# A shorter parameter chain, ten groups turned ahead of the convolution, and small loads on another queue

**Profiler page.** One profiled execution on the slowest core, in us unless ns is written; L12 is line 12 of the kernel. 1 busy time (PEld: TensorE's weight loads), 2 busy tenths in 40 slices (PEclk: granted clock), 3 DMA queues, 4 the chain that ended last, 5 costly groups with the idle time before them and its releaser, 6 DMA issues.

```text
span 1184.3 us, 15015 instructions
## 1 busy us (share of the span) xinstructions
PE 1155.2 (98%) x5562; PEld 952.6 (80%) x5562; DVE 891.4 (75%) x964; ACT 848.6 (72%) x1396; POOL 221.0 (19%) x136
## 2 busy tenths in 40 slices
PE   5899999999999999999999999999999999999996
PEld 4899998788788878878878878888888888888883
DVE  6698854777777777777777898887777777777775
ACT  6533212888788788788878797778788788788773
POOL 0022000211332332121121241211211211211213
PEclk9899999999999999999999999999999999999999
DMA  8587868531464366434443775555434434444514
GB/s 296 159 267 247 286 200 266 145 81 54 116 162 114 108 163 158 130 100 107 107 107 95 239 206 153 163 177 143 107 103 111 107 103 111 107 101 113 151 48 166
DMA packets 66975, 173.94 MB, mean 147 GB/s; under 512 B 11654, under 2 KB 17222, under 8 KB 66902
## 3 DMA queue, kind: packets, MB, share of 16 engines
q1 hardware_dynamic: 66870, 172.95, 50.8%
q0 software_dynamic: 32, 0.03, 0.0%
HBM read 159.94 MB, written 15.83 MB: 148 GB/s over the span
## 4 chain that ended last, share of the span: by engine, by line
PE 92%; SPq 3%; DVE 2%; DMA 1%; issue 1%; POOL 0%; ACT 0%; DVEq 0%; POOLq 0%
PE pair L1211 27%; PE pair L1232 26%; PE pair L1252 26%; PE pair L1166 10%; DMA toep<-kernel_padded 1%; SPq L352 1%; DMA kernel_padded<-k_sb 0%; PE pair L1146 0%; POOL o L591 0%; DVE arg L746 0%; DVE y_nat L881 0%; PE pair L1281 0%; PE pair L1314 0%; SPq L377 0%; DVE turns L841 0%
## 5 line engine op out<-in xcount | busy, mean ns | idle before, releaser
L985 DVE SCALAR_TENSOR_TENSOR acc<-pair,s_down,acc 128x1024 f32<-128x1024 f32 x328 | 420.5, 1283 | 197.8 <-PE pair L1252 197.4
L667 ACT ACTIVATE pair<-pair,ratio 128x512 f32<-128x512 f32 x616 | 381.7, 665 | 100.5 <-PE pair L1211 100.2
L686 ACT ACTIVATE pair<-pair,ratio 128x512 f32<-128x512 f32 x581 | 360.2, 659 | 122.0 <-PE pair L1232 121.9
L1211 PE MATMUL pair<-high,wg 128*128 128x512 f32 x704 | 278.8, 396 | 0.0
L1211 PE MATMUL pair<-low,wg 128*128 128x512 f32 x704 | 276.5, 393 | 0.0
L1232 PE MATMUL pair<-high,wu 128*128 128x512 f32 x672 | 267.7, 398 | 0.4 <-DVE sil L963 0.4
L1252 PE MATMUL pair<-mid_h,wd 128*128 128x512 f32 x688 | 267.7, 391 | 0.0
L1252 PE MATMUL pair<-mid_l,wd 128*128 128x512 f32 x672 | 264.7, 394 | 0.0
L1232 PE MATMUL pair<-low,wu 128*128 128x512 f32 x672 | 263.2, 392 | 0.0
L543 POOL CAST mid_h<-sil 128x1024 fp32r<-128x1024 f32 (+1 forms) x43 | 45.1, 1049 | 695.7 <-DVE sil L963 685.0
L1211 PEld LDWEIGHTS pair<-high,wg 128*128 128x128 f32 x704 | 132.1, 188 | 31.7 <-ACT pair L667 1.1
(11 more groups left out here) (157 smaller groups left out, 598.8 us busy)
## 6 DMA issues: line engine op xcount, KB each, us to landing
q_in<-rows_backwards SPq DMA_DIRECT2D x86, 512.0 KB, 4.6
z_in<-zeros_plus_one SPq DMA_DIRECT2D x130, 256.0 KB, 4.7
toep<-kernel_padded SPq DMA_DIRECT2D x64, 512.0 KB, 6.7
q_in<-_L_ffn_down_qweight_dram SPq DMA_DIRECT2D x42, 512.0 KB, 4.8
u_all<-in_x_dram SPq DMA_DIRECT2D x16, 512.0 KB, 10.0
x_fin<-in_x_dram SPq DMA_DIRECT2D x12, 512.0 KB, 8.3
out_dram<-x_fin SPq DMA_DIRECT2D x12, 512.0 KB, 5.3
high_parts<-staged SPq DMA_DIRECT2D x8, 512.0 KB, 3.0
```

The lines of the kernel that those rows point to most:

```text
L667: act.activation(gate_ps[:, tb, :], gate_ps[:, tb, :], ACT.Copy, scale=ratio[:, 0, G * t + g:G * t + g + 1]).then_inc(gate_scaled, 1)
L686: act.activation(up_ps(tau)[:, tb, :], up_ps(tau)[:, tb, :], ACT.Copy, scale=ratio[:, 1, G * t + g:G * t + g + 1]).then_inc(up_scaled, 1)
L985: dve.scalar_tensor_tensor(out=acc[:, hid, :], in0=ps, scalar=scale, in1=acc[:, hid, :], op0=ALU.mult, op1=ALU.add).then_inc(down_taken, 1)
L1211: mm = pe.matmul(gate_ps[:, tb, :], w["g"][tau % 2][:, g, :], rows[:, g, 512 * tb:512 * tb + 512], start=g == 0 and part == 0, stop=part = ...
```

**Old kernel.**

| | before |
|---|---|
| time, median of 3 | 1186.89 us (1185.52 to 1187.82) |
| profiled execution | 1186.11 us, span 1184.3 us |
| TensorE busy | 1155.2 us, 98% of the span |
| VectorE, ScalarE busy | 891.4 us, 848.6 us |
| first matmul of the convolution | at 37.79 us |
| first matmul of the feed-forward | at 198.70 us |
| granted TensorE clock, mean | 0.992 |
| moved by the DMA engines | 173.94 MB, mean 147 GB/s |

**Reference program.**

```python
# kernel of the convolution
dt = exp(log_dt)                                   # [64]
A  = -exp(log_A_real) + 1j * A_imag                # [64, 64]
Cs = (C_re + 1j * C_im) * (exp(A * dt) - 1) / A
K  = 2 * real(einsum('hn,hnl->hl', Cs, exp(A * dt * arange(1024))))
y  = causal_conv(x * mask, K) + x * mask * D       # through an FFT
y  = y * mask
# feed-forward, 1024 -> 2752 -> 1024, weights q * s - (z + 1) * s in groups of 128
gate, up = y @ Wg, y @ Wu
out = x + float16((gate * sigmoid(gate) * up) @ Wd)
```

**Modification.** The exponential and sine arguments of the parameters take fewer instructions on VectorE: the cosine's argument comes from the sine's, one form of `exp - 1` is corrected by a clipped difference, and `C * conj(A) / |A|^2` is formed before the sines are known, with three products on GpSimd. ScalarE copies two of the four parameters. The tiles of the kernels alternate between two halves. Ten groups of `x` (before: thirteen) are turned ahead of the convolution, in four banks of PSUM (before: two), and six inside it. Some first loads and the loads of scales, zeros and shifts go from SyncE's queue to ScalarE's, the latter during the convolution; two loads of `x` come behind the first Toeplitz loads.

```diff
+HEAD_TURNS = 10
+def place_of(c):
+    return (0, 4, 8)[c] if c < 3 else 8 * ((c + 1) % 2), CHUNKS[c][1]
...
-        turn_ps = bank[0:2]
+        turn_ps = bank[0:2] + bank[4:6]
+        def turned_in(g, k):
+            return turn_ps[(2 * g + k) % 4 if g < HEAD_TURNS else k]
...
         def _(sp):
-            sp.dma_start(logs[:, 0:1], log_dt.rearrange("(h o) -> h o", o=1)).then_inc(logs_in, 16)
             sp.dma_start(logs[:, 1:1 + NS], log_A).then_inc(logs_in, 16)
             sp.dma_start(ai_in[:], A_imag).then_inc(ai_loaded, 16)
+            sp.dma_start(c_in[:], C).then_inc(c_loaded, 16)
             sp.dma_start(tab[:], ctab).then_inc(tab_in, 16)
-            sp.dma_start(x_in(0), x_rows(0)).then_inc(x_loaded[0], 16)
-            sp.dma_start(ident[:], ident_in).then_inc(ident_in_sb, 16)
-            sp.dma_start(x_in(1), x_rows(1)).then_inc(x_loaded[1], 16)
-            sp.dma_start(c_in[:], C).then_inc(c_loaded, 16)
-            sp.dma_start(x_in(2), x_rows(2)).then_inc(x_loaded[2], 16)
+            for g in range(3, 6):
+                sp.dma_start(x_in(g), x_rows(g)).then_inc(x_loaded[g], 16)
             sp.wait_ge(d_clear, 1)
...
-            for g in range(3, NG):
+            for g in range(6, 14):
                 sp.dma_start(x_in(g), x_rows(g)).then_inc(x_loaded[g], 16)
...
-            sp.dma_start(shifts[:], stab).then_inc(shifts_in, 16)
-            load_rows()
             store_kernels(0)
             load_toeplitz(0)
             store_kernels(1)
             load_toeplitz(1)
+            for g in range(14, NG):
+                sp.dma_start(x_in(g), x_rows(g)).then_inc(x_loaded[g], 16)
...
-                if g < 8:
-                    for r in (2 * g, 2 * g + 1):
+                if 1 <= g < 9:
+                    for r in (2 * g - 2, 2 * g - 1):
                         turn_rows(r)
...
+            pool.wait_ge(ai_loaded, 16)
+            pool.wait_ge(c_loaded, 16)
+            for to, a, b in ((norm, ai_in[:], ai_in[:]), (w_re, c_in[:, :, 1], ai_in[:]), (w_im, c_in[:, :, 0], ai_in[:])):
+                pool.tensor_tensor(to[:], a, b, ALU.mult).then_inc(products_ready, 1)
...
         def _(act):
+            act.dma_start(logs[:, 0:1], log_dt.rearrange("(h o) -> h o", o=1)).then_inc(logs_in, 16)
+            act.dma_start(ident[:], ident_in).then_inc(ident_in_sb, 16)
+            for g in range(3):
+                act.dma_start(x_in(g), x_rows(g)).then_inc(x_loaded[g], 16)
...
+            act.wait_ge(are_ready, 1)
+            act.activation(exp_are[:], are[:], ACT.Exp).then_inc(first_done, 1)
             act.wait_ge(ident_in_sb, 16)
+            act.activation(warm[:], ident[:, 0:1], ACT.Sin)
+            act.wait_ge(aim_ready, 1)
+            for n in range(2):
+                act.copy(par_h[:, 0, n, :], are[:]).then_inc(par_ready, 1)
+                act.copy(par_h[:, 1, n, :], aim[:]).then_inc(par_ready, 1)
+            act.wait_ge(first_args, 1)
+            act.activation(sn[:], arg_s[:], ACT.Sin).then_inc(first_done, 1)
+            act.wait_ge(first_args, 2)
+            act.wait_ge(tab_in, 16)
+            act.activation(cs[:], arg_c[:], ACT.Sin, bias=tab[0:H, C_NHPI:C_NHPI + 1]).then_inc(first_done, 1)
+            take_rows(0, 3)
+            sizes(1, 0, 8)
+            act.activation(warm[:], ident[:, 0:1], ACT.Sin)
+            take_rows(3, 4)
+            angles(0)
+            take_rows(4, 8)
+            angles(1)
+            take_rows(8, HEAD_TURNS)
+            sizes(2, *place_of(2))
+            angles(2)
...
             for g in range(NG):
-                if g < 3:
-                    take_turned(13 + g)
+                if HEAD_TURNS + g < NG:
+                    take_rows(HEAD_TURNS + g, HEAD_TURNS + g + 1)
...
+                if g == 0:
+                    act.wait_ge(rows_clear, 2)
+                if g < 2:
+                    load_scale_rows(g, (gs, us)[g])
+                    load_zero_rows(g, (gz, uz)[g])
+                if g == 2:
+                    load_down_rows()
+                    act.dma_start(shifts[:], stab).then_inc(shifts_in, 16)
+                if g == 4:
+                    act.copy(ident16[:], ident[:]).then_inc(ident16_ready, 1)
...
             dve.wait_ge(tab_in, 16)
-            arguments(0)
-            combine(0)
+            exp_sizes(0, 0, 8)
+            turn_angles(0)
+            reduce_angles(0)
             dve.wait_ge(lens_in, 16)
             do(dve.tensor_copy(lens[:], lens_i[:]))
+            combine(0)
+            turn_angles(1)
+            dve.wait_ge(d_loaded, 16)
+            take_kernel(0)
+            reduce_angles(1)
             for c in range(KT):
                 dve.tensor_scalar(mask_t[:, c, :], lens[:], col(C_LCOL + c), None, ALU.is_gt)
-            dve.wait_ge(d_loaded, 16)
-            take_kernel(0)
-            arguments(1)
             combine(1)
+            exp_sizes(8, 8, 8)
+            turn_angles(2)
             take_kernel(1)
-            arguments(2)
+            reduce_angles(2)
             combine(2)
...
+                pe.wait_ge(x_loaded[g], 16)
                 for k in range(2):
-                    if g:
-                        pe.wait_ge(u_all_ready, 2 * g + k - 1)
+                    n = 2 * g + k
+                    if n >= 4:
+                        pe.wait_ge(u_all_ready, n - 3 if g < HEAD_TURNS else n - 1)
...
-            for g in range(6):
+            for g in range(3):
                 turn(g)
             pe.wait_ge(par_ready, 8)
...
-            for g in range(6, 10):
+            for g in range(3, 6):
                 turn(g)
...
-                    if g < 2 and hh == 1:
-                        multiply_kernel(1 + g)
+                    if g == 1 and hh == 1:
+                        multiply_kernel(2)
...
             multiply_kernel(0)
-            for g in range(10, 13):
+            for g in range(6, HEAD_TURNS):
                 turn(g)
+            multiply_kernel(1)
             for hc in range(NG // 4):
                 for q in range(4):
                     convolve(hc, q)
-                    if 4 * hc + q < 3:
-                        turn(13 + q)
-                    if 4 * hc + q == 5:
+                    if HEAD_TURNS + 4 * hc + q < NG:
+                        turn(HEAD_TURNS + 4 * hc + q)
+                    if 4 * hc + q == 6:
                         turn_scales()
```

More of the change, by code:

```diff
@@ L211, in build_program @@
                 dt, eA = exps[:, 0:1], exps[:, 1:1 + NS]
-                (are, are_arg, aim, exp_are, half_aim, arg_s, arg_c, sn, cs, em1, t1, t2, t3, zr, zi, inv) = (
-                    sbe(n, [H, NS]) for n in ("are", "are_arg", "aim", "exp_are", "half_aim", "arg_s", "arg_c", "sn",
-                                              "cs", "em1", "t1", "t2", "t3", "zr", "zi", "inv"))
+                (are, aim, exp_are, half_aim, arg_s, arg_c, sn, cs, em1, far, t1, t2, t3, zr, p1, p2, p3, p4, inv, norm, w_re,
+                 w_im) = (sbe(n, [H, NS]) for n in (
+                     "are", "aim", "exp_are", "half_aim", "arg_s", "arg_c", "sn", "cs", "em1", "far", "t1", "t2", "t3",
+                     "zr", "p1", "p2", "p3", "p4", "inv", "norm", "w_re", "w_im"))
+                v1, v2 = power[:, 0:NS], logs[:, 0:NS]
             y_nat = sbo("y_nat", [P, 2, KT, P])
@@ L256, in build_program @@
         dve_step = sem("dve_step")
-        f_args, f_done = sem("f_args"), sem("f_done")
+        are_ready, aim_ready = sem("are_ready"), sem("aim_ready")
+        first_args, first_done = sem("first_args"), sem("first_done")
+        products_ready = sem("products_ready")
+        sizes_ready, sizes_done = sem("sizes_ready"), sem("sizes_done")
+        angles_ready, angles_done = sem("angles_ready"), sem("angles_done")
         par_ready, par_turned = sem("par_ready"), sem("par_turned")
@@ new lines, in _, with sizes, angles @@
+            act.dma_start(ident[:], ident_in).then_inc(ident_in_sb, 16)
+            for g in range(3):
+                act.dma_start(x_in(g), x_rows(g)).then_inc(x_loaded[g], 16)
+            def sizes(v, at, n):
+                act.wait_ge(sizes_ready, v)
+                act.activation(size[:, at:at + n], size[:, at:at + n], ACT.Exp).then_inc(sizes_done, 1)
+            def angles(c):
+                at, n = place_of(c)
+                act.wait_ge(angles_ready, c + 1)
+                act.activation(arg[:, at:at + n], arg[:, at:at + n], ACT.Sin).then_inc(angles_done, 1)
+                act.activation(cosine[:, at:at + n], cosine[:, at:at + n], ACT.Sin, bias=tab[:, C_NHPI:C_NHPI + 1]
+                               ).then_inc(angles_done, 1)
@@ new lines, in take_turned, with take_rows @@
+            def take_turned(g, k):
+                act.wait_ge(u_turned, 2 * g + k + 1)
+                act.copy(u_all[:, g, 4 * k:4 * k + 4, :].rearrange("p c (h b) -> p c h b", h=HG),
+                         turned_in(g, k).rearrange("p (c b h) -> p c h b", c=4, h=HG)).then_inc(u_all_ready, 1)
+            def take_rows(g0, g1):
```

(128 more changed lines are left out.)

87 lines of the change are left out of this document (7 added, 80 removed).

**Forecast.** The parameter chain was taken to bound the kernel ahead of the convolution, TensorE once it runs. Terms of -6.5 (earlier start), +2.7 (turns) and -0.6 (multiplication) gave -4.4 us, so 1182.5 us, range 1178.8 to 1186.2.

**After the run.** About level: a run takes 0.46% less time than it did.

The changed kernel takes 1179.7 us (median of 9 runs, 1178.57 to 1182.99), the kernel before 1185.52 us in the same comparison: a ratio of 0.9954, 95% interval 0.9942 to 0.9967, 5.8 us by the medians. The profiled execution took 1178.57 us, the fastest of the nine, with a span of 1176.8 us; so the two traces stand 7.5 us apart where the medians stand 5.8 apart. The feed-forward's start is read here from TensorE's timeline, which has it at 198.54 before where the chain of waits has 198.70.

What follows compares the result with a forecast made beforehand.

Steps and rivals of the forecast that it cites:

- forecast sum: Whole kernel: -6.5 us from the earlier first matmul, +2.7 for turns, -0.6 for a kernel multiplication, together -4.4 us.
- SyncE's queue holds the first store, worth 1.7 us: Before the convolution: the first kernels' store waits, kernels ready, while SyncE issues small loads; moving these is worth 1.7 us.
- The parameters near 15 us, the first kernels at 23 to 24, the sine table loaded in time: VectorE's chain before the convolution: turned parameters near 15 us, not 19.48; first kernels near 23 to 24, not 29.5.
- The store meets a full queue and lands near 27, the first matmul near 31: Convolution's start: x loads occupy the engines until about 25 us; store landed near 27, first matmul near 31, 6.5 earlier.
- A similarly slow start of the convolution: Convolution's first 16 matmuls: 4.69 us before, expected similarly slow after the change.
- Three turns more inside the convolution, 2.7 us: Inside the convolution: three more groups of x turned there, 0.91 us each, giving back 2.7 us.
- One kernel multiplication left it, 0.58 us: Inside the convolution: one kernel multiplication of 0.58 us leaves it, counted as -0.6 us.
- ScalarE has slack for the small loads: ScalarE's queue: small loads cost it some microseconds of issue, where it has slack.

**Why the prediction was right, and where it missed.**

The prediction was 1182.5 us, a gain of 4.4 us, within 1178.8 to 1186.2; measured were 1179.7 and 5.8 us. The direction and the place were right, by single traces: the convolution's first matmul moved from 37.79 to 29.69 us, 8.1 us earlier, and the feed-forward from 198.54 to 190.49, with 986 us behind it in both traces. The number came nearer than its working: by the traces the start of the feed-forward gained 8 us, near twice the forecast sum, because two terms were missed in the same direction, 1.6 us of start and 2.4 of clock. That the medians show 5.8 and the time stayed within the range is in part luck.

**The main cause.** The convolution starts earlier, by 8.1 us in the traces, and TensorE no longer waits 3.31 us for its first tile, so that the first 64 matmuls take 9.38 us at full clock instead of 11.81. The part tried alone that does most of this is the move of sixteen loads of scales and zeros and one of shifts out of SyncE's queue, where they stood ahead of the store of the first kernels. Moved alone in the kernel before, they gave a ratio of 0.9973 (0.9954 to 0.9992), 3.2 us, the clock's part of it included; put back into the changed kernel, the ratio went from 0.9954 (0.9942 to 0.9967) back to 0.9977 (0.9958 to 0.9996), intervals that overlap a little. The shorter parameter chain alone gave 1.0001 (0.9983 to 1.0019).

How much of the loads' worth is the earlier start and how much the clock was not separated. Where the loads stayed in place and 24 useless transposes filled TensorE's idle time ahead of the convolution, the ratio was 0.9977 (0.9962 to 0.9993), as good as moving the loads. Over all executions the mean granted clock was 0.9923 to 0.9931 in the kernels whose traces show 3 to 4 us of idle time there (the one before, that with the chain alone, and the changed one with the loads put back), and 0.9947 to 0.9961 in the others (the changed kernel has 0.9956). So the clock can be the larger part of what the loads cost; this is argued from the means.

In single traces the start came 2.9 us earlier by moving the loads (37.79 to 34.90), then 3.0 by the new order with the old chain (to 31.93), then 2.2 by the chain (to 29.69). Steps of this size are not sure to a microsecond or two: with the transposes added, which begin after the store, the old order started the convolution at 36.17. The new order is several things (first loads on two queues, turns in four banks, the sine table loaded ahead, masks behind the first kernels), which were neither tried without the loads' move nor separated, so its rank beside the loads is not shown; turning thirteen groups ahead in place of ten gave 0.9937 (0.9916 to 0.9958), so ten as such are not the reason.

Step by step:

- *SyncE's queue holds the first store, worth 1.7 us.* Right for the profiled execution, where the store went at 31.29 and the kernels were ready at 29.54, but the hold is not steady: with the transposes added, the queue was through at 29.20, ahead of the kernels at 29.42. What goes with the small loads in all four traces that have them ahead of the store, and what the prediction left out, is a slower landing: 2.40 to 3.37 us, against 1.47 to 1.90 in the four without. With the loads alone moved, the store went 2.02 us earlier, landed in 1.60 us instead of 2.46, and the start moved by 2.89. With them put back into the changed kernel the store took 3.37 us to land instead of 1.49. That its data came behind theirs is argued; no trace tells them apart. The Trainium skill, "DMA: Bandwidth & Descriptors", section "Queues, rings and completion order", says that each DMA engine takes the descriptors of a ring in their order; these landing times agree with it.
- *The parameters near 15 us, the first kernels at 23 to 24, the sine table loaded in time.* Right: the copy of the parameters went from 19.48 to 15.43 and the first kernels from 29.39 to 23.55, and VectorE's wait for the first sines fell from 2.05 to 0.78 us.
- *The store meets a full queue and lands near 27, the first matmul near 31.* This step failed. The loads of `x` began on two queues and moved 388 GB/s from 10 to 20 us; they were nearly through by 24 (share 0.78 from 20 to 24), the store landed at 25.28, and the first matmul came at 29.69. Nor did the Toeplitz load set the start any more: its first tile, issued at 25.28, took 4.0 us and was there near 29.3, while the second kernels came from VectorE at 29.27 and their multiplication, now ahead of the convolution, ran from 29.32.
- *A similarly slow start of the convolution, so nothing in the sum for the clock.* This failed too, and it is the largest error of the sum. Before, TensorE was idle for 3.31 us ahead of the first matmul and the first 64 matmuls took 11.81 us; after, it came straight from the second kernel multiplication, and they took 9.38 at full clock. That this is a part of its own was shown by filling the idle time of the kernel before with 24 useless transposes: the first 64 took 9.55 us, the mean granted clock of all executions rose from 0.9931 to 0.9961, and the ratio was 0.9977 (0.9962 to 0.9993), 2.7 us, though in that trace the start itself also came 1.6 us earlier. Two other traces show the low clock behind an idle TensorE: 0.50, the level of 1.2 GHz, from 32 to 36 us behind 3.08 us of idle (the loads put back into the changed kernel) and from 36 to 40 us behind 4.06 us (the chain alone). The Trainium skill, "TensorE: Matmul & The Clock Gate", section "What's actually happening", says that the array's clock follows how busy it has lately been, at 1.2 or 2.4 GHz; these rows agree.
- *Three turns more inside the convolution, 2.7 us.* Right: 0.91 us each on the chain of waits. One kernel multiplication left it, 0.58 us.
- *ScalarE has slack for the small loads.* Right in the trace: TensorE's waits inside the convolution are all for Toeplitz tiles, 1.7 us, none for ScalarE.

With the measured terms the sum is -8.10 (start) + 2.73 (turns) - 0.58 (multiplication) - 2.43 (clock) + 0.41 (a new wait for the third group's Toeplitz tile) = -7.97 us; the feed-forward starts 8.05 earlier. The profiled executions differ by 7.5, as the feed-forward is 0.5 longer after. The medians give 5.8, because the profiled execution after, the fastest of its nine, lies 1.1 below its median and the one before 0.6 above.

So in the traces the change gives 8.1 us by the earlier start and 2.4 by the clock, and takes 2.7 back by three more turns inside the convolution.

What stays open: the share of the clock in the loads' worth, the parts of the new order, and the time that the shorter chain is worth within the changed kernel. With the old chain put back the start came 2.24 us later, but the ratio was 0.9956 (0.9938 to 0.9974) beside 0.9954 (0.9942 to 0.9967).

**What to carry to other kernels.**

A small store that starts a long stage has two conditions, its data and its place in the queue; find both times in the trace, since shortening the one that is not last gives little (a ratio of 1.0001 for the shorter chain alone), and loads that are not needed yet can cost it issue time and landing time. Look at the queue in more than one execution, as its own time varies (13.1 to 14.7 us for the same 17 loads). When the start of a TensorE stage moves, look at what TensorE does in the microseconds ahead of it and price the first matmuls at the clock that this leaves, because a wait removed there can pay twice. Work that is moved off the head of a stage must be charged where it lands (0.91 us a turn here).

**What was not expected of the hardware.**

- The idle time alone does not tell the clock behind it. Inside the convolution of the kernel with thirteen groups turned ahead, 1.46 us of idle were followed by a clock of 0.59 from 100 to 104 us, and 16 matmuls took 4.16 us that take 2.49 at full clock. In the changed kernel 1.25 us of idle ahead of 172.07 were followed by 128 matmuls in 18.59 us, full speed; with the old chain put back into it, 2.58 us of idle ahead of the second kernel multiplication left the clock at 1.00 (28 to 36 us).
- The same 17 small loads took SyncE 14.7 us to issue in the profiled kernel before (16.53 to 31.24), 13.9 us with the chain alone (16.14 to 30.04), 13.1 us with the transposes added (16.14 to 29.20) and 13.1 us with the loads put back into the changed kernel (11.82 to 24.92): the queue's own time is not a constant to the half microsecond.
- With the loads off its queue, the first store (16 KB) landed in 1.47 to 1.90 us (four traces); with them ahead of it, in 2.40 to 3.37 (four traces).
